# Two windowed-attention layers: finer groups of row tops, other places for the bias projection and the fills, and key constants by one GpSimd copy

### What is the reference?

```python
# one layer, one image; WS = 14, 12 heads of 16 channels, MLP 768
xn   = layer_norm(x)                     # then zero-padded from 16x16 to 28x28, cut in four 14x14 windows
q,k,v = split(win @ qkv_w + qkv_b)       # padded tokens have q, k, v = the bias alone
attn = einsum(q * HD**-0.5, k)
attn = attn + rel_h[:, :, :, :, None] + rel_w[:, :, :, None, :]   # products of q with relative positions
out  = softmax(attn) @ v                 # over the 196 positions of the window
x    = x + (out @ proj_w + proj_b)       # cut back to 16x16
x    = x + gelu(layer_norm(x) @ fc1_w + fc1_b) @ fc2_w + fc2_b
```

### What does the change do?

- The tops come in four groups (heads 0-1, 2-3, 4-7, 8-11) instead of three. The addition of a top to the scores of a head reads 32 rows instead of 128, and the additions of a group's heads are issued together.
- The scatter of the padded tokens' values is two products (tops, then sums) on a high and low part that GpSimd makes.
- The constant rows of `k_stack` are written by one GpSimd copy of a 128x256 tile to all 12 heads, instead of a memset and four DMA copies; the k rows are stacked over it. `ident` is loaded second of all, `wp` earlier.
- The first relative products come ahead of k's products, v's products come after the last relative ones.
- The projection of v's bias: in layer 0 ahead of the stacked rows, for layer 1 at the end of layer 0.
- x is added to the projection on VectorE, ahead of the second norm, instead of by a matmul; x and fc2's bias enter the second sum ahead of the norm's transposes.
- Fills are spread over other places. Half of layer 0's `w1_lo` is made by GpSimd.

```diff
-TOP_LO = 64
-TWICE = 2
+TOP_GROUPS = ((0, 2), (2, 4), (4, 8), (8, 12))
+TOPS = len(TOP_GROUPS)
+GROUP_OF = [g for g, (first, end) in enumerate(TOP_GROUPS) for _ in range(first, end)]
...
-FILL_ROW, FILL_START, FILL_PADS, FILL_STACK, FILL_NORM, FILL_SPLIT, FILL_REL = 4, 5, 4, 2, 8, 1, 2
+FILL_ROW, FILL_START, FILL_NORM, FILL_SPLIT, FILL_NEXT = 4, 3, 2, 3, 3
...
-        norm_t, norm1_bank = (A, B), C
+        norm_t, norm1_banks = (A, B), (C, DD)
         q_banks, k_banks, rel_banks, v_bank = (E, F), (G, H), (C, DD), A
-        pad_banks, scatter_bank = (B, E), F
-        pair_scores, key_banks, tops_banks, av_banks = (AB, CD), (E, F, E, F, A, E, F, A, B, C, DD, E), (G, G, G), (H, G, F)
-        bias_bank, den_banks, summed = G, (B, A, E), (C, DD)
+        pad_banks = (B, E)
+        pair_scores, key_banks, tops_bank, av_banks = (AB, CD), (E, F, E, F, E, F, A, B, C, DD, E, F), G, (H, G, F)
+        bias_bank, den_banks, summed = H[:, TOK + 2 * TILES * HEADS:TOK + 2 * TILES * HEADS + D], (B, A, E), (C, DD)
...
+            sp.dma_start(ident[:, :], const["ident"]).then_inc(s_ident, 16)
             load_qkv(0, 0)
+            sp.dma_start(rows, const["rows"]).then_inc(s_rows, 16)
             load_qkv(0, 1)
-            sp.dma_start(rows, const["rows"]).then_inc(s_rows, 16)
             load_qkv(0, 2)
-
-            def constant_rows(dst, at, count):
-                sp.dma_start(dst.bitcast(F32).rearrange("p (n h) t -> p n (h t)", h=TWICE), rows[at, :].unsqueeze(1)
-                             .broadcast_to([count, HEADS // TWICE, TWICE * TOK])).then_inc(s_stack_rows, 16)
 
             sp.wait_ge(s_rows, 16)
             sp.wait_ge(s_rest, 1)
-            for part in range(3, PARTS):
-                constant_rows(k_stack[rows_of(part, HD), :, :], rows_of(part, HD), HD)
-            sp.wait_ge(s_rest, 2)
-            constant_rows(q_stack[R_MASK:R_MASK + 4, :, :], slice(R_WINDOW, R_WINDOW + 4), 4)
+            sp.dma_start(q_stack[R_MASK:R_MASK + 4, :, :].bitcast(F32), rows[R_WINDOW:R_WINDOW + 4, :].unsqueeze(1)
+                         .broadcast_to([4, HEADS, TOK])).then_inc(s_mask_rows, 16)
             sp.dma_start(misc[:, :], const["misc"]).then_inc(s_misc, 16)
+            load_wp(0)
...
+                sp.wait_ge(s_keyrows, 1)
...
-            pool.memset(k_stack[R_REST:P, :, :].bitcast(F32), 0.0).then_inc(s_rest, 1)
+            pool.memset(q_stack[R_REST:P, :, :].bitcast(F32), 0.0).then_inc(s_rest, 1)
...
+            def split_pads(l, j):
+
+                hi, lo = pack_parts[0:PADT, j, :], pack_parts[PACK_LO:PACK_LO + PADT, j, :]
+                pool.wait_ge(s_scat, 2 * l + j)
+                pool.tensor_copy(hi, pack[0:PADT, j, :]).then_inc(s_packhi, 1)
+                pool.wait_ge(s_packhi, 2 * l + j + 1)
+                pool.tensor_tensor(lo, pack[0:PADT, j, :], hi.bitcast(F32), ALU.subtract).then_inc(s_pack, 1)
+                pool.wait_ge(s_pack, 2 * l + j + 1)
...
-                    pool.memset(q_stack[R_REST:P, :, :].bitcast(F32), 0.0).then_inc(s_rest, 1)
-                    pool.wait_ge(s_rest, 2)
-                    qkv_weights_low()
+                    rel_weights(0)
+                    pool.wait_ge(s_qwlo, 1)
+                    pool.wait_ge(s_rows, 16)
+                    pool.tensor_copy(k_stack[:, :, :], rows.unsqueeze(1).broadcast_to([P, HEADS, TOK])).then_inc(s_keyrows, 1)
+                    v_weights_low()
...
+                top_parts(l, 1)
+                pool.wait_ge(s_ptot, l + 1)
+                split_pads(l, 1)
+                top_parts(l, 2)
                 add_proj_bias(l)
-                top_parts(l, 1)
                 if l == 0:
                     w1_high(0)
+                    w1_low()
...
-                if l > 0:
-                    proj_bias_out(l)
-                pads_out(l)
-                if l == 0:
-                    proj_bias_out(l)
+                if l == 0:
+                    proj_bias_out(0)
+                pads_out(l, 0)
                 neg_out(l, 0)
                 for h in range(HEADS):
 
-                    if h == 3:
+                    if h == 2:
                         neg_out(l, 1)
+                    if h == 4:
+                        pads_out(l, 1)
+                        neg_out(l, 2)
...
+            def add_x(l):
+                for a in range(TILES):
+                    dve.wait_ge(s_pr, TILES * l + a + 1)
+                    dve.wait_ge(s_xpb, l + 1)
+                    dve.tensor_tensor(x_pb[:, a, :], summed[a][:, 0:D], x_pb[:, a, :], ALU.add).then_inc(s_xa, 1)
...
-                tops(l, 0)
+                tops(l, 1)
                 row_maxima(l, 2)
                 row_maxima(l, 3)
-                tops(l, 1)
+                tops(l, 2)
                 row_maxima(l, 4)
                 row_maxima(l, 5)
-                tops(l, 2)
+                tops(l, 3)
+                top_parts(l, 3)
                 pad_arguments(l)
-                neg_out(l, 2)
+                neg_out(l, 3)
+                av_out(l, 0)
+                pad_sums(l)
                 if l == 0:
                     w1_low(0, 0)
-                pad_sums(l)
-                if l == 0:
-                    w1_low(0, 1)
-                av_out(l, 0)
+                reciprocals(l, 0)
                 av_out(l, 1)
-                reciprocals(l, 0)
+                normalise(l, 0)
                 reciprocals(l, 1)
-                normalise(l, 0)
+                normalise(l, 1)
                 reciprocals(l, 2)
-                normalise(l, 1)
                 normalise(l, 2)
-                norm(1, l, [bank[:, 0:D] for bank in summed], s_pr, lambda a: TILES * l + a + 1)
+                add_x(l)
+                norm(1, l, [x_pb[:, a, :] for a in range(TILES)], s_xa, lambda a: TILES * l + a + 1)
...
-                for done, count in ((s_dq, 32), (s_dk, 32), (s_dql, 16), (s_dkl, 16), (s_drh[0], 16), (s_drl[0], 16),
-                                    (s_drh[1], 16)):
+                pe.wait_ge(s_rlo, 2 * l + 1)
+                for done, count, fills in ((s_dq, 32, (0, 0)), (s_dk, 32, (0, 2)), (s_dql, 16, (0, 0)), (s_dkl, 16, (1, 2)),
+                                           (s_drh[0], 16, (0, 0)), (s_drl[0], 16, (1, 2)), (s_drh[1], 16, (1, 1))):
                     pe.wait_ge(done, count * (l + 1))
-                    if done in (s_dk, s_dkl, s_drh[0], s_drh[1]):
-                        fill(FILL_STACK, H)
+                    fill(fills[l], C)
...
-            def by_key_close(l, h):
-                g = h // QUAD
-                if h % QUAD == 0:
-                    pe.wait_ge(s_negt, QUADS * l + g + 1)
-                    pe.wait_ge(s_sel, 1)
+            def by_key_close(l, heads):
+
+                g = GROUP_OF[heads[0]]
+                pe.wait_ge(s_negt, TOPS * l + g + 1)
+                pe.wait_ge(s_sel, 1)
                 for at, count in ((0, NEAR), (NEAR, TOK)):
-                    last = pe.matmul(key_banks[h][:, at:at + count], sel[:, h % QUAD:h % QUAD + 1].broadcast_to([P, P]),
-                                     neg_t[g][:, 0:count], start=False, stop=True, skip_group_check=True)
-                last.then_inc(s_st, 1)
-
-            def by_key(l, h):
-                by_key_open(l, h)
-                by_key_close(l, h)
+                    for h in heads:
+                        i = h - TOP_GROUPS[g][0]
+                        part = slice(i * VW, (i + 1) * VW)
+                        last = pe.matmul(key_banks[h][:, at:at + count], sel[part, i:i + 1].broadcast_to([VW, P]),
+                                         neg_t[g][part, 0:count], start=False, stop=True, skip_group_check=True)
+                        if at == NEAR:
+                            last.then_inc(s_st, 1)
...
-            def projection_start(l):
-
-                pe.wait_ge(s_xpb, l + 1)
-                pe.wait_ge(s_ex, HEADS * (l + 1) - 1)
-                for a in range(TILES):
-                    pe.matmul(summed[a][:, 0:D], ident[:, :], x_pb[:, a, :], start=True, stop=False)
 
             def projection(l, g):
                 pe.wait_ge(s_att, QUADS * l + g + 1)
+                if g == 0:
+                    pe.wait_ge(s_ex, HEADS * l + 10)
                 for a in range(TILES):
                     last = pe.matmul(summed[a][:, 0:D], att[g][:, a * P:(a + 1) * P], wp[l][:, g, :],
-                                     start=False, stop=(g == QUADS - 1))
+                                     start=(g == 0), stop=(g == QUADS - 1))
                     if g == QUADS - 1:
                         last.then_inc(s_pr, 1)
 
             def fc2_start(l):
 
-                for a in range(TILES):
-                    pe.matmul(summed[a][:, 0:D], ident[:, :], vectors[l][:, R_FC2, :], start=False, stop=False, skip_group_check=True)
+                pe.wait_ge(s_vec[l], 16)
+                for a in range(TILES):
+                    pe.wait_ge(s_xa, TILES * l + a + 1)
```

(175 more changed lines are left out.)

111 lines of the change are left out of this document (61 added, 50 removed).

### What did one profiled run look like?

The page is one execution under the profiler, slowest core; times in us unless marked ns, Lnnn a source line. Parts: engine busy times, 40 slices in busy tenths (PEclk is TensorE's granted clock), DMA queues, the critical chain, the costliest instruction groups (busy, mean ns, idle before and its releaser), DMA issues.

```text
span 110.7 us, 1964 instructions; the slowest of 8 cores (106.4 to 110.7 us)
## 1 busy us (share of the span) xinstructions
PE 99.0 (89%) x729; PEld 79.3 (72%) x729; DVE 58.8 (53%) x155; ACT 39.7 (36%) x92; POOL 29.6 (27%) x62
## 2 busy tenths in 40 slices
PE   6848998759899999989996999996899999989990
PEld 1317995249799769579953999474799878939990
DVE  0466524668482757679566441645976126584000
ACT  0643323400169445025624521230227675103511
POOL 7599821411270000269220102250410000020000
PEclk9999999995899999999999999579959999999999
DMA  2966798859999983000000079510000000000002
GB/s 70 147 200 188 162 276 235 258 148 216 241 277 210 247 243 104 1 0 6 0 0 3 0 221 271 150 39 0 0 0 0 6 0 0 3 0 0 6 0 71
DMA packets 7336, 11.07 MB, mean 100 GB/s; under 512 B 997, under 2 KB 4197, under 8 KB 7326
## 3 DMA queue, kind: packets, MB, share of 16 engines
q1 hardware_dynamic: 6392, 9.70, 34.3%
q10 hardware_dynamic: 934, 1.24, 3.9%
HBM read 6.17 MB, written 0.20 MB: 57 GB/s over the span
## 4 chain that ended last, share of the span: by engine, by line
PE 36%; issue 33%; POOL 9%; DMA 8%; DVE 7%; ACT 2%; POOLq 1%; ACTq 0%; DVEq 0%
PE bank_cd L875 8%; PE bank_g L809 6%; DMA ident<-c_ident 5%; PE bank_cd L1041 4%; PE bank_ab L809 3%; DVE row_max L699 3%; DMA q_stack<-rel_hi 3%; PE bank_ab L921 3%; POOL w_hi L338 3%; PE bank_e L815 2%; PE bank_h L815 2%; PE bank_e L809 2%; POOL rel_heads L314 2%; PE bank_h L809 2%; PE bank_ab L823 1%
## 5 line engine op out<-in xcount | busy, mean ns | idle before, releaser
L815 PE MATMUL bank_h<-blank 128*128 128x512 bf16 x51 | 13.7, 401 | 1.5 <-DVE blank L751 1.0
L300 POOL TENSOR_TENSOR norm_rstd<-norm_var,minus_half 128x2 f32<-128x2 f32 x4 | 2.8, 701 | 35.3 <-DVE norm_var L619 35.3
L699 DVE TENSOR_REDUCE row_max<-bank_ab 128x4 f32<-128x1024 f32 x6 | 7.3, 1224 | 5.7 <-PE bank_ab L921 5.7
L815 PEld LDWEIGHTS bank_h<-blank 128*128 128x128 bf16 x51 | 5.0, 102 | 7.4 <-issue 1.8
L875 PEld LDWEIGHTS bank_cd<-q_full,rel_heads 96*84 96x84 f32 x112 | 9.6, 156 | 0.4
L875 PE MATMUL bank_cd<-q_full,rel_heads 96*84 96x32 f32 (+1 forms) x112 | 9.7, 242 | 0.0
L1041 PE MATMUL bank_cd<-w,hid 128*128 128x192 f32 x48 | 8.8, 325 | 0.0
L699 DVE TENSOR_REDUCE row_max<-bank_cd 128x4 f32<-128x1024 f32 x6 | 7.3, 1215 | 1.4 <-PE bank_cd L921 1.4
L1041 PEld LDWEIGHTS bank_cd<-w,hid 128*128 128x128 f32 x48 | 7.7, 189 | 0.0
L449 ACT ACTIVATE xn_hi<-bank_ab 128x256 fp32r<-128x256 f32 x8 | 2.8, 384 | 13.5 <-PE bank_ab L823 13.5
L664 DVE TENSOR_TENSOR rel_lo<-bank_cd,rel_hi 84x512 fp32r<-84x512 f32 x4 | 2.7, 686 | 8.1 <-ACT rel_hi L472 8.1
(11 more groups left out here) (217 smaller groups left out, 248.9 us busy)
## 6 DMA issues: line engine op xcount, KB each, us to landing
w_in<-in_fc_w SPq DMA_DIRECT2D x2, 768.0 KB, 12.7
qkv_in<-in_qkv_w SPq DMA_DIRECT2D x6, 192.0 KB, 7.9
w<-in_fc_w SPq DMA_DIRECT2D x2, 576.0 KB, 14.4
k_stack<-hid SPq DMA_DIRECT2D x4, 192.0 KB
q_stack<-q_hi SPq DMA_DIRECT2D x4, 192.0 KB, 4.3
k_stack<-k_hi ACTq DMA_DIRECT2D x4, 192.0 KB, 4.5
q_stack<-rel_lo SPq DMA_DIRECT2D x4, 168.0 KB
wp<-in_proj_w SPq DMA_DIRECT2D x2, 288.0 KB, 9.2
```

What stands on the lines that cost most here:

```text
L300: pool.tensor_tensor(norm_rstd[i][:, :], norm_var[i][:, :], minus_half[:, :], ALU.pow).then_inc(n_rstd[i], 1)
L699: dve.tensor_reduce(row_max[:, 2 * p:2 * p + 2, :].rearrange("p h a -> p (h a)"), pair_scores[p % 2][:, :].rearrange("p (x t) -> p x t", t ...
L815: pe.matmul(bank[:, :], blank[:, :], blank[:, 0:1].broadcast_to([P, 512]), start=True, stop=True)
```

### How fast was the old version?

| what | value |
|---|---|
| time, median of 3 | 111.58 us (111.17 to 111.67) |
| the profiled execution | 112.54 us; span of its slowest core 110.7 us |
| spans of the 8 cores | 106.4 to 110.7 us |
| busy | PE 99.0 (89%), PEld 79.3, DVE 58.8 (53%), ACT 39.7 (36%), POOL 29.6 (27%) |
| granted clock, core 0, 22.3 to 31.0 / 70.0 to 76.0 / 76.0 to 90.0 us | 0.80 / 0.74 / 0.88 |
| granted clock, mean of core 0 / of core 4 | 0.954 / 0.997 |
| fills (L815) on bank_h | 51 of 401 ns, 13.7 us |
| DMA | 11.07 MB, 7336 packets |

### Faster or slower?

The kernel now needs 4.3% more time.

| | before | changed |
|---|---|---|
| median time | 111.62 us (111.17 to 111.67, and one of 117.47) | 116.28 us (116.18 to 116.54) |
| ratio of the times | | 1.043, 95% interval 1.039 to 1.048 |
| span of the slowest core, profiled execution | 110.7 us | 114.4 us |
| a core whose clock stayed up (core 4) | 107.4 us, clock 0.997 | 107.3 us, clock 1.000 |

A forecast was written before the change was run, and what follows sets the result against it. Both layers were taken as bound by a serial chain: stacking copies, scores by query, row maxima, tops, exponentials. Savings of 0.5 + 0.5 + 3.7 + 1.3 + 2.4 = 8.4 us took 111.6 to 103.2 us, range 100.4 to 107.0.

The forecast's parts named there:

- The copy takes about 2.8 us and ends before k's rows need it: Start of the layers: the GpSimd copy, twice as wide as a 1.41 us one, takes about 2.8 us, ending in time.
- With four row copies off the DMA queues the first maxima start 0.5 us earlier, 1.0 with the identity: Start: the GpSimd copy relieves the DMA queues of four row copies, so the first maxima start about 0.5 us earlier.
- Loading the identity earlier gives 0.5 us: Start: first transposes wait until 7.12 us for the identity, the normalised tile is ready near 6.5; earlier loading gives about 0.5.
- The bias projection and the finer tops give 3.7 us in layer 0, the finer tops 2.4 in layer 1: Maxima to exponentials: moving layer 0's projection (2.20) and copy (0.34), with finer tops, gives 3.7 us; layer 1 gives 2.4.
- The last transposition and its copies take 1.9 us after the last maximum: Layer 1, between tops and totals and the last four exponentials: 1.9 us of the 12.7 us counted after the change.
- Moving the second bias projection and the fills brings the scores of layer 1 forward by 1.3 us: Layer 1 start: projection (2.12) and eight fills (1.90) end at 75.39; stacked rows, due near 74, then set it: 1.3 us.
- The additions of x and the moved start of the second product cancel: VectorE's additions of x cost about 0.7 us per layer; starting the second product before the transposes returns 0.65: nothing net.
- The strongest way to the other side: Both layers: late stacked rows cost 3 us each, lower TensorE clock through the exponentials 3 more: 115 us; slower given 0.04.

### Why was the prediction wrong?

The kernel became slower, 111.62 to 116.28 us, because in layer 0 TensorE stood still for 2.05 us waiting for q, and its clock then fell to half, 1.2 of 2.4 GHz, for some 14 to 17 us: on seven of the eight cores of the profiled execution, and by the mean clocks (0.94 or less) on 26 of 32 cores in four executions. Filling that wait with nine matmuls of no use, with q as late as before, brought the ratio to the kernel before from 1.043 to 0.967 (116.28 and 108.87 us, on two occasions) and kept every core's mean clock at 0.997 or more. Between cores of one execution the fall is worth 7.0 us (first row maximum at 32.17 against 25.19 us). q was late because VectorE first made the low part of k's weights, which GpSimd had made in the kernel before; these 0.55 us of work took 2.06 us beside the GpSimd copy that the change adds. With q taken first, and the copy left, the kernel took 107.36 us, 0.954 of the kernel before. Giving the low part back to GpSimd was not tried.

By the Trainium skill, page "SBUF — State Buffer", section "SBUF: two separate sides", VectorE and GpSimd share a port pair by an exclusive lock, which an instruction of VectorE with two SBUF inputs needs while GpSimd reads SBUF. This case's traces agree: the subtraction with both inputs in SBUF ended 0.4 us after the copy did, those with one input in PSUM took 0.29 us in the middle of it, and in the kernel before a subtraction of the same size (q's weights) took 0.55 us beside a GpSimd memset, which reads nothing. In the changed kernel that one was held up too, 0.95 us beside GpSimd's relative heads (7.33 to 8.14 us), and TensorE's first product waited for it.

By the Trainium skill, page "TensorE: Matmul & The Clock Gate", section "HAM oscillation — how this bites in real kernels", a wait of TensorE for DMA between bursts of matmuls, there about 3 to 5 us long, brings its clock down to half. The granted clocks here agree in kind, but the wait was shorter: 2.05 us were enough on most cores.

Point by point:

- *The copy takes about 2.8 us and ends before k's rows need it.* Right on both: 2.75 us, from 8.61 to 11.36. The failed step is that nothing else was charged to it: I priced the copy by its own length and did not ask which VectorE instruction stands beside it (the subtraction, 2.06 instead of 0.55 us), and who waits behind that one (q, and with it TensorE, 2.05 us). Nor had the sum a term for the clock, which cost 7.0 us on the slowest core.
- *With four row copies off the DMA queues the first maxima start 0.5 us earlier, 1.0 with the identity.* On core 4, with the clock up in both kernels, the first maximum came 1.2 us later (24.00 to 25.19 us), all of it because q was 1.3 us late: from q on the stretch took 13.35 and 13.23 us. With q taken first that stretch took 12.71 us, 0.6 less than before, on a core with the clock up.
- *Loading the identity earlier gives 0.5 us.* Wrong. The transposes did start earlier (7.26 to 5.98 us, of which 0.6 only because x itself landed earlier). But q's weights now load behind the identity and landed later (rounding started at 7.04 instead of 5.25 us), and that took over as the bound. q was written at 11.96 instead of 10.65 us on the full-clock cores; with q taken first it was written at 10.39, so that little of the 0.5 was there even then.
- *The bias projection and the finer tops give 3.7 us in layer 0, the finer tops 2.4 in layer 1.* Mis-sized: 0.7 and nothing. On cores with the clock up in both kernels, the stretch from the first maximum to the end of the exponentials went from 14.79 to 14.13 us in layer 0 and from 13.57 to 13.62 in layer 1. I had read them from core 0, whose clock was down just there (0.66 in 25 to 30 us, 0.89 in 75 to 90): its stretches were 16.37 and 15.12 us long, so that I counted about 1.6 us of lost clock in each as work that the change would remove. In layer 0 the first exponential did come 2.5 us sooner after the first maximum (6.53 to 4.01 us), but the last four only 0.7; the next point shows in layer 1 what holds them.
- *The last transposition and its copies take 1.9 us after the last maximum.* From the end of the last maximum to the first of the last four exponentials passed 3.7. The timeline of layer 1 in the changed kernel, core 4, shows what stands between:

```profile
82.04 0.17 DVE L742 TENSOR_TENSOR top<-row_max,pad_t 128x8 f32<-128x8 f32 x1
...
83.07 1.02 PE L1018 MATMUL bank_h<-probs,v_ones 128*32 128x256 f32 x16
83.18 0.42 DVE L756 TENSOR_SCALAR neg_t<-bank_g 128x256 fp32r<-128x256 f32 x1 [0.52 <-PE bank_g L976]
...
84.02 0.72 PE L993 MATMUL bank_cd<-q_stack,k_stack 128*128 128x224 f32 x4
...
85.13 0.37 PE L1005 MATMUL bank_cd<-neg_t,sel 32*128 32x224 f32 x2
...
85.65 1.03 ACT L535 ACTIVATE probs<-bank_cd 128x480 f32<-128x480 f32 x2 [0.79 <-PE bank_f L1005]
```

  The negated tops were ready at 83.60, but the product with v (83.07) and the opening of the last four heads' scores (84.02) stand ahead of the addition (85.13) in TensorE's order. The first exponential came 1.5 us earlier (79.52 to 78.00 us), but the last four decide, and they start where they did (85.82 and 85.65 us). That moving the product with v would give this back was not tried.
- *Moving the second bias projection and the fills brings the scores of layer 1 forward by 1.3 us.* 0.8: from q to the first maximum 13.41 before, 12.58 us after, at full clock.
- *The additions of x and the moved start of the second product cancel.* Right: from the end of the last exponential to the start of the second norm's last step 7.58 and 7.67 us at full clock.
- *The strongest way to the other side: a GpSimd copy slowed by VectorE's work holds the stacked rows back, and an emptier TensorE gets a lower clock through the exponentials; 115 us.* Nearest to what happened, in time and in kind, but with the parts exchanged: it was the copy that blocked VectorE, and the clock fell in the first products and stayed up in the exponentials. That the time came near is luck. Giving this 0.04 was the error of judgement: the page before showed a clock that falls on some cores, and the change took k's products, which had run while q was written, out of that very place.

In sum, by the profiled cores: 107.4 us at full clock and 3.3 us of lost clock on the slowest core before; 107.3 and 7.1 after. The change's work itself gave nothing until q was taken first, which brought all spans of the profiled execution to 104.0 to 105.4 us: 2 to 3.4 us less than 107.4 at full clock, where 8.4 had been forecast. Undoing the copy alone, with the subtraction left on VectorE ahead of q, did not bring the time back (115.20 us): there other GpSimd work blocked the same subtraction on some cores (up to 2.21 us), and on others TensorE waited for the stacked rows (on one core 1.24 and 2.00 us) and its clock fell behind that wait.

### What carries over to other kernels?

Before adding a GpSimd instruction that reads SBUF for some us, look in the timeline for each VectorE instruction with two SBUF inputs that falls beside it, and for what follows that one in VectorE's order; put the result that TensorE waits for first. Where TensorE's work is reordered, add up the longest stretch in which it will have nothing to do: one wait of 2 us cost 7 us on the slowest core here, and nine useless matmuls prevented it. Read the length of a stretch from a core whose granted clock is 1.0 there, and count the clock as a term of its own.

### What did the runs show of the hardware?

- Waits of TensorE of 1.76 to 2.06 us brought the clock to half on seven of the eight cores of the profiled execution (26 of 32 cores by the mean clocks of four); one of 2.04 us passed without harm on core 4. What sets the cores apart stays open. On core 6 the granted clock was still 1.00 when TensorE took up work again at 12.73 us, and fell at about 14.0, in the middle of back-to-back matmuls: the row in which the clock falls need not be the one that is to blame.
- A wait is not the only thing in front of a fall. In the kernel before, the clock of cores 1 to 3 was at half from about 18 to 21 us, though TensorE had issued matmuls without a wait above 0.31 us since 9 us; no run here shows why.
- Whether two instructions block each other can hang on tenths of a us. With the GpSimd copy undone, the VectorE subtraction behaved differently by core: on core 3 it started 0.12 us after a GpSimd product of SBUF operands and took 2.21 us, over two GpSimd instructions; on core 0 it started later and took 0.56 us. In the kernel with q taken first, the low part of q took 1.32 us instead of 0.69, beside GpSimd's subtraction of 1.32 us; what that cost was not tried.
- Additions that read 32 rows run side by side: the four heads' first additions all started at 82.28 us on core 4, where the kernel before started one head's addition about every 0.46 us.
